# Wide attention with its heads on row halves of the array, sums per query and values beside each tile of keys

### Which function is being tuned?

```python
q = x_n @ Wq                                     # (B, 1024, 16*64)
k, v = split(concat([x_n, ctx_n], 1) @ Wkv)      # (B, 1101, 16*64)
weight = einsum('bhld,bhnd->bhln', q * scale, k * scale)
weight = where(full_mask, weight, neg)           # masks context rows only
out = einsum('bhln,bhnd->bhld', softmax(weight), v)
x = x + out.reshape(B, 1024, 1024) @ Wout        # then experts, narrow attention, quantised FFN
```

### What was edited?

Each head's 64 dimensions stay on their own row half. Scores take four terms of 64 rows per head (high by high, high by low, low by high, and a row of ones by the maxima), the two heads alternating. The products for the maxima alternate the heads too. q and k are written straight to their operands, without staging and DMA copies. The sums come with queries on partitions (one column per tile of 128), eight reciprocals replace 512 columns of them, and each head's output projection is scaled in VectorE's addition. The order of a unit is written out in one list. The low parts of the weights are split ahead by GpSimd in the value phase, and the context's mask is applied by overwriting masked rows of the context with the first row of `x_n`.

```diff
-def side_jobs(j):
-    m = [("max", i) for i in range(16)]
-    k = [("k", i) for i in range(3)]
-    c0, c1, out0, out1 = ("cmax", 0), ("cmax", 1), ("out", 0), ("out", 1)
-    q, turn, total = ("q", (j + 2) % UNITS), ("turn", 0), ("sum", 0)
-    if j % 2 == 0:
-        return [(m[0:2], m[2:3]), (m[3:5], [k[0]]), (m[5:7], [total]), (m[7:8], []), (m[8:9], [k[1], m[9]]),
-                (m[10:12], [m[12], k[2]]), (m[13:16], [c0, c1]), ([turn, q], []), ([out0], [out1])]
...
+SIDE = ("max", "cmax", "q", "k", "turn", "sum", "out")
+PAIRED = ("max", "cmax", "out")
+def unit_order(j):
+    m = [("max", i) for i in range(16)]
+    s, v = [("s", t) for t in range(NKT)], [("v", t) for t in range(NKT)]
+    k = [[("k", i)] if j % 2 == 0 else [] for i in range(3)]
+    out = [("out", i) for i in range(4)]
+    return [s[0], s[1], *m[0:2], v[0], s[2], *m[2:4], *k[0], v[1], s[3], *m[4:6], ("sum", 0), v[2],
+            s[4], *m[6:8], v[3], s[5], *m[8:10], *k[1], v[4], s[6], *out[0:2], *m[10:12], *k[2], v[5],
+            s[7], *m[12:14], *out[2:4], v[6], s[8], *m[14:16], ("cmax", 0), ("cmax", 1), v[7],
+            ("q", (j + 2) % UNITS), ("turn", 0), v[8]]
...
                 if kind == "max":
+                    head, tile, half = i % 2, i // 4, i // 2 % 2
...
+                elif kind == "sum":
+                    nc.vector.reciprocal(o_inv[:, :], bank[:, 0:8]).then_inc(side_done, 1)
                 elif kind == "out":
-                    tile = i
-                    dst = x[:, tile:tile + 2, :].rearrange("p t d -> p (t d)")
-                    nc.vector.tensor_tensor(dst, bank[:, :], dst, ALU.add).then_inc(side_done, 1)
+                    tile, head, local = i
+                    dve.wait_ge(side_done, n)
+                    for at in range(2):
+                        last = nc.vector.scalar_tensor_tensor(
+                            out=x[:, tile + at, :], in0=bank[:, at * D:(at + 1) * D],
+                            scalar=o_inv[:, 4 * head + local + at:4 * head + local + at + 1],
+                            in1=x[:, tile + at, :], op0=ALU.mult, op1=ALU.add)
+                    last.then_inc(side_done, 1)
...
                 elif kind == "max":
-                    h, tile = i // 8, (i // 2) % 4
-                    last = pe.matmul(bank[:, :], q1[unit % 2][h][:, tile * P:(tile + 1) * P],
-                                     k1[kslot][h][:, (i % 2) * TB:(i % 2 + 1) * TB], start=True, stop=True)
+                    rows, tile, half = rows_of[i % 2], i // 4, i // 2 % 2
+                    last = pe.matmul(bank[:, :], qh[unit % 2][rows, tile * P:(tile + 1) * P],
+                                     kh[kslot][rows, half * TB:(half + 1) * TB], start=True, stop=True)
                 elif kind == "cmax":
-                    pe.matmul(bank[:, 0:4 * CP], onesr[0:1, :], mrow[0:1, b, :, :].rearrange("o t c -> o (t c)"),
-                              start=True, stop=True, skip_group_check=True)
+                    rows = rows_of[i]
...
                     for h in range(2):
-                        last = pe.matmul(bank[rows_of[h], :], ones[:, :], acc[pslot][:, h, :], start=True, stop=True)
+                        for tile in range(4):
+                            at = 4 * h + tile
+                            last = pe.matmul(bank[:, at:at + 1], acc[pslot][:, h, tile * P:(tile + 1) * P], ones[:, :],
+                                             start=(at == 0), stop=True, skip_group_check=True)
                 elif kind == "out":
-                    pe.wait_ge(norm_done, units + (1 + 1))
+                    pe.wait_ge(o_copied, units + 1)
+                    rows = rows_of[i % 2]
                     for tile in range(2):
-                        last = pe.matmul(bank[:, tile * D:(tile + 1) * D],
-                                         o_norm[:, (2 * i + tile) * P:(2 * i + tile + 1) * P],
-                                         wo[:, ds(pslot, 1), :], start=(tile == 0), stop=True, skip_group_check=True)
+                        local = 2 * (i // 2) + tile
+                        last = pe.matmul(bank[:, tile * D:(tile + 1) * D], o_raw[rows, local * P:(local + 1) * P],
+                                         wop[rows, :], start=(tile == 0), stop=True, skip_group_check=True)
...
             def scores(j, t):
                 rows = P if t < NKT - 1 else CP - 1
                 dst = sc[(j * NKT + t) % 2]
-                for h in range(2):
-                    for m, (kk, qq) in enumerate(((k1, q1), (k2, q2))):
-                        last = pe.matmul(dst[0:rows, h, :], kk[j // 2][h][:, t * P:t * P + rows], qq[j % 2][h][:, :],
-                                         start=(m == 0), stop=(m == 1))
+                k_h, k_l, q_h, q_l, q_m = kh[j // 2], kl[j // 2], qh[j % 2], ql[j % 2], qm[j % 2]
+                keys = slice(t * P, t * P + rows)
+                terms = ((k_h, keys, q_h), (k_h, keys, q_l), (k_l, keys, q_h), (onesr, slice(0, rows), q_m))
+                for m, (kk, cols, qq) in enumerate(terms):
+                    for h in range(2):
+                        last = pe.matmul(dst[0:rows, h, :], kk[rows_of[h], cols], qq[rows_of[h], :],
+                                         start=(m == 0), stop=(m == 3))
                 last.then_inc(sc_ready, 1)
...
+                    def bank_free(n):
+                        last, pairs_ago = user_before(n)
+                        pe.wait_ge(side_done, p * JOBS + (PRO + last + 1 - JOBS * pairs_ago))
+
+                    def side_job(kind, i, n):
+                        bank_free(n)
+                        if kind in PAIRED and i % 2 == 0:
+                            bank_free(n + 1)
...
                     pe.wait_ge(row_in, u * 32 + 32)
```

More of the change, by code:

```diff
@@ L305, in _ @@
                 sp.wait_ge(stored[i], 16 * (TILES // 2))
+        @block.gpsimd
+        def _(pool):
+            pool.wait_ge(wqk_in, 16 * 4)
+            for s in range(2):
+                nc.gpsimd.tensor_copy(whigh[:, :, s, :], wraw[:, :, s, :]).then_inc(qk_high, 1)
+                pool.wait_ge(qk_high, s + 1)
+                nc.gpsimd.tensor_tensor(wrest[:, :, s, :], wraw[:, :, s, :], f32(whigh[:, :, s, :]), ALU.subtract)
         @block.vector
@@ L427, in attention_phase @@
+def attention_phase(nc, wraw, wrest, par_in, wout, mask, mask_cols, yh, yl, ctx_h, ctx_l, v_dram, x, ident):
+    orders = [unit_order(j) for j in range(UNITS)]
+    plan = [[job for job in order if job[0] in SIDE] for order in orders]
+    flat = [job for unit in plan for job in unit]
     JOBS = len(flat)
[L428 to L432, removed]
+    first_job = [sum(len(unit) for unit in plan[:j]) for j in range(UNITS)]
+    prologue = ([("q", 0)] + [("k", i) for i in range(3)] + [("max", i) for i in range(16)]
+                + [("cmax", 0), ("cmax", 1), ("turn", 0), ("q", 1)])
@@ L433, in attention_phase @@
     PRO = len(prologue)
-    on_dve = [sum(kind != "sum" for kind, _ in flat[:n]) for n in range(JOBS + 1)]
-    DVE_JOBS = on_dve[JOBS]
-    sums = [n for n, (kind, _) in enumerate(flat) if kind == "sum"]
+    last_out = [max(first_job[j] + n for n, (kind, _) in enumerate(plan[j]) if kind == "out") for j in range(UNITS)]
     SPLITS = sum(kind in "qk" for kind, _ in flat)
     PRO_SPLITS = sum(kind in "qk" for kind, _ in prologue)
-    splits = [("q" if kind == "q" else "k") for kind, _ in prologue + flat if kind in "qk"]
@@ L462, in attention_phase @@
         wl = al.sb("wl", [P, KT, 2, P], F32R)
-        wo = al.sb("wo", [P, PAIRS + 1, D])
+        wo = al.sb("wo", [P, PAIRS, D])
+        wop = al.sb("wop", [P, D])
         KW = S + CP
[L467 to L470, removed]
+        qh, ql, qm = ([al.sb(f"{n}{s}", [P, TB], F32R) for s in range(2)] for n in ("qh", "ql", "qm"))
+        kh, kl = ([al.sb(f"{n}{s}", [P, KW], F32R) for s in range(2)] for n in ("kh", "kl"))
         v = [al.sb(f"v{b}", [P, NKT, P]) for b in range(B)]
@@ L532, in row_of_maxima @@
                 for h in range(2):
-                    sp.dma_start(f32(q2[slot][h][DH:DH + 1, :]).rearrange("o (t p) -> o t p", p=P),
+                    sp.dma_start(f32(qm[slot][h * DH:h * DH + 1, :]).rearrange("o (t p) -> o t p", p=P),
                                  f32(maxrow[4 * h:4 * h + 4, :])).then_inc(row_in, 16)
[L536 to L541, removed]
-                for h in range(2):
[L543 to L554, removed]
@@ L556, in _ @@
             load_values(0, 0)
             load_values(1, 0)
[L558 to L563, removed]
+            sp.dma_start(wo[:, :, :], wout.rearrange("(n p) d -> p n d", p=P)).then_inc(wo_in, 16)
+            sp.wait_ge(qm_zero, 2)
@@ L565, in pair @@
+            row_of_maxima(PRO - 2, 0)
             def pair(p, last):
-                n = h = 0
+                n = 0
                 for j in range(UNITS):
[L568 to L574, removed]
+                    for kind, i in plan[j]:
+                        if kind == "turn":
```

(131 more changed lines are left out.)

166 lines of the change are left out of this document (46 added, 120 removed).

### What did one profiled run look like?

How to read it: one execution, slowest core, us unless ns; L and a number is a source line. 1 busy time by engine, 2 the same in 40 slices (tenths; PEclk the granted TensorE clock), 3 DMA queues, 4 the chain that set the end, 5 groups by cost and what they waited for, 6 DMA issues and landing times. The chain is left out here.

```text
span 1717.7 us, 22022 instructions
## 1 busy us (share of the span) xinstructions
PE 1452.5 (85%) x6801; PEld 877.0 (51%) x6801; DVE 1070.5 (62%) x1682; ACT 692.5 (40%) x912; POOL 754.6 (44%) x340
## 2 busy tenths in 40 slices
PE   3958999999999999999999999988997666688008
PEld 2834545555455455555455555545765545467008
DVE  5244565565665665665655656654687698576875
ACT  4412333333334333333333333325454433348654
POOL 2014566565665665665655656652100332102450
PEclk9968999999999999999999999997998888889558
DMA  3452223223213213213222222213101100000001
GB/s 134 192 130 57 51 58 74 53 52 88 51 40 89 50 40 89 50 44 85 57 51 71 68 52 59 57 38 122 44 1 34 52 1 1 1 0 0 0 0 50
DMA packets 77680, 93.82 MB, mean 55 GB/s; under 512 B 16064, under 2 KB 48172, under 8 KB 77638
## 3 DMA queue, kind: packets, MB, share of 16 engines
q1 hardware_dynamic: 77638, 93.28, 20.4%
HBM read 26.47 MB, written 11.12 MB: 22 GB/s over the span
## 5 line engine op out<-in xcount | busy, mean ns | idle before, releaser
L622 POOL TENSOR_TENSOR att_acc<-att_acc,att_probs 128x1024 f32<-128x1024 f32 (+1 forms) x224 | 542.3, 2421 | 228.8 <-ACT att_probs L671 157.9
L723 DVE TENSOR_REDUCE att_mx<-att_side 128x1 f32<-128x512 f32 x528 | 339.9, 680 | 138.8 <-PE att_side L833 138.8
L671 ACT ACTIVATE att_probs<-att_sc 128x1024 f32<-128x1024 f32 x256 | 259.0, 1024 | 356.2 <-PE att_sc L863 352.3
L863 PE MATMUL att_sc<-att_q,att_k 128*128 128x512 f32 (+1 forms) x1152 | 325.9, 409 | 2.9 <-DMA att_q<-att_maxrow 2.9
L871 PE MATMUL att_po<-att_probs,att_v 128*64 128x512 f32 (+1 forms) x1152 | 310.7, 618 | 0.0
L863 PEld LDWEIGHTS att_sc<-att_q,att_k 128*128 128x128 f32 (+1 forms) x1152 | 203.6, 185 | 95.0 <-issue 29.2
L833 PE MATMUL att_side<-att_k,att_q 128*128 128x512 f32 x528 | 204.1, 435 | 34.2 <-DMA att_q<-att_stage 18.0
L833 PEld LDWEIGHTS att_side<-att_k,att_q 128*128 128x128 f32 x528 | 97.2, 191 | 156.9 <-DVE att_mx L723 77.4
L617 POOL TENSOR_TENSOR att_acc<-att_probs 128x1024 f32<-128x1024 f32 x32 | 76.0, 2376 | 203.4 <-ACT att_probs L671 203.4
L753 DVE RECIPROCAL att_o_inv<-att_side 128x128 f32<-128x128 f32 x132 | 116.1, 922 | 31.5 <-PE att_side L849 31.5
L746 DVE TENSOR_TENSOR att_stage<-att_side,att_stage 128x512 fp32r<-128x512 f32 (+1 forms) x85 | 51.1, 601 | 129.5 <-ACT att_stage L647 129.5
(11 more groups left out here) (303 smaller groups left out, 2292.0 us busy)
## 6 DMA issues: line engine op xcount, KB each, us to landing
att_k<-att_stage SPq DMA_DIRECT2D x204, 128.0 KB, 2.3
att_q<-att_stage SPq DMA_DIRECT2D x68, 256.0 KB, 3.9
att_q<-att_stage SPq DMA_DIRECT2D x68, 128.0 KB, 3.7
v_scratch<-val_vs SPq DMA_DIRECT2D x16, 512.0 KB
att_v<-v_scratch SPq DMA_DIRECT2D x16, 512.0 KB
moe_raw<-w_upT SPq DMA_DIRECT2D x2, 1408.0 KB
res_x<-x SPq DMA_DIRECT2D x4, 512.0 KB, 6.0
moe_raw<-w_downT SPq DMA_DIRECT2D x2, 1024.0 KB
```

Of the source, the lines that this page charges most:

```text
L622: nc.gpsimd.tensor_tensor(a[0:rows, :, :], a[0:rows, :, :], slot[0:rows, :, :], ALU.add).then_inc(acc_done, 1)
L671: nc.scalar.activation(dst, src, ACT.Exp).then_inc(exp_done, 1)
L723: nc.vector.tensor_reduce(mx[:, i // 2, i % 2:i % 2 + 1], bank[:, :], AX.X, ALU.max).then_inc(side_done, 1)
L863: last = pe.matmul(dst[0:rows, h, :], kk[j // 2][h][:, t * P:t * P + rows], qq[j % 2][h][:, :], start=(m == 0), stop=(m == 1))
```

### What were the times without the change?

| | |
|---|---|
| time, median of 3 | 1717.3 us |
| the profiled execution: its own time, its span | 1719.72 us, 1717.7 us |
| busy over the span | PE 1452.5 us (85%), DVE 1070.5, ACT 692.5, POOL 754.6 |
| busy in the stretch 500 to 733 us (inside the attention; matmuls are modelled to their ends) | PE 228.57 of 233 us, DVE 143.26, ACT 86.11, POOL 144.87, granted clock 1.00 |
| values L871, 1152 matmul records | 310.7 us busy, mean 618 ns |
| scores L863, 1152 records of two f32 shapes | 325.9 us busy, mean 409 ns |
| products for the maxima L833, 528 records | 204.1 us busy, mean 435 ns |
| output projection L853, 264 records | 76.1 us busy, mean 413 ns |
| reciprocals L753 on DVE, 132 | 116.1 us busy, mean 922 ns |

### What did the forecast say?

TensorE was taken to bound the attention; its changed work and waits summed to about +2.3 us in each of 32 units, +75 us, less some 10 us in the prologue, giving 1780 us, range 1700 to 1850.

### Did it help?

The kernel now needs 10.4% more time.

The changed kernel takes 1896.6 us (median of 4 runs, 1892.8 to 1898.95) against 1717.31 us before it: ratio 1.1043, 95% interval 1.1024 to 1.1062. It is slower by 179 us, and lies above the predicted range. PE is TensorE, DVE VectorE, ACT ScalarE, POOL GpSimd; a unit is one of the attention's 32 rounds.

A forecast was written before the change was run, and what follows sets the result against it.

The forecast's parts named there:

- the stretches ahead of the loop: Prologue before the attention's 32 units: forecast to save some 10 us in all.
- the wait for the row of maxima: End of each unit: only the last values follow the turn, so PE stands about 3 us.
- its sum of PE's new time and waits: Attention loop: PE's changed work and waits together add about +2.3 us a unit, +75 us in 32 units.
- TensorE bounds the attention: Attention: TensorE busy 228.57 of 233 us, so savings in DMA copies, 512-column reciprocals and staging were already hidden.
- The waits for copied q and k: Each unit: PE's waits for the copied operands go, about 0.6 us saved.
- Score matmuls on row halves: Scores: eight 64-row matmuls replace four of 128 rows; about 0, up to +1 us in nine tiles.
- The products for the maxima: Each unit: 16 products at 0.32 us each become eight pairs, about -2.4 us.
- the context's maxima: Each unit: two mask products are lost, -0.7 us.
- The four output jobs: Output projection: two jobs become four, tiles on the same half hardly overlap; 2.3 becomes about 3.6 us, +1.3.
- The sums: Each unit: sixteen one-column records, each paying its weight load, take some 2 us instead of 1, +1.

### Why was the prediction wrong?

A unit is one of the 32 rounds of the attention (512 queries of one batch for one pair of heads). Its time is split here into TensorE's work at full clock, its idle time, and what it lost by running at half clock, worked out from windows of half a microsecond of each trace.

The main cause: the change made TensorE's work shorter, by 1.60 us a unit (30.98 to 29.38), but the order of work written with it made TensorE wait 4.9 us more in each of 32 units, and the waits, with a run of one-column matmuls, dropped its clock from 2.4 to 1.2 GHz, which cost another 2.9 us. That is 6.24 us a unit, 200 us; the stretches ahead of the loop (13.8 us, where the prediction had some 10) and behind it (6.5 us) gave 20 us back, and 179 us were measured. Of this the prediction had the wait for the row of maxima, about 3 us a unit. The step that failed is its sum of PE's new time and waits: it put at nothing, without a reason, TensorE's waits for side banks that VectorE had yet to empty (2.7 us a unit measured) and the half clock (2.9 us). With the same matmuls and only the order of the side jobs changed the kernel took 1674.1 us (ratio to the kernel before 0.9772), 222 us less than the change as it stood.

Point by point:

- *TensorE bounds the attention, and what VectorE and the DMA copies save is hidden.* Right: VectorE's busy time fell by 79 us and the DMA traffic by 55 MB over the span, and the time rose.
- *Only the last values follow the turn, so PE stands about 3 us for the row of maxima in each unit.* Right: 2.86 us in the unit looked at, 88 us in all. Putting the turn ahead of q left 0.3 us of it. The waits for copied q and k that it took off, about 0.6 us a unit, were there before (18.0 us in 31 waits) and are gone.
- *Score matmuls on row halves cost nothing or up to 1 us a unit.* Right: a tile took 1.04 us before and after in the rows compared. Over all nine tiles, added up from start to start, the scores took 9.0 us a unit before and 9.4 in the kernel with the order mended and 64-column sums, 0.4 more.
- *The products for the maxima save 2.4 us a unit, the context's maxima 0.7.* Right for the first (5.1 to 2.75 us by the same reckoning), low for the second (1.7 to 0.6).
- *The four output jobs would cost 1.3 us a unit more, since matmuls on the same half stand in a row.* Wrong: eight took 1.13 us, as four did before. With the scores ordered in fours by head a unit took the same time as with alternating ones (30.78 and 30.74 us), so runs on one half do overlap with the next run on the other.
- *The sums go from 1 to 2 us.* Their own time was right (1.95 us), their effect was not: see the clock.
- *The side jobs fit their banks as before.* This was never written down, and is the first of the two terms that failed. The prediction counted PE's work and one wait; it did not follow the three banks through the new list. Two-bank jobs stand directly behind each other there (outputs before maxima, maxima before outputs, maxima before the context's maxima), and PE waited for VectorE 0.86, 0.78 and 0.78 us in each unit, and 0.48 us more where keys are made. With these jobs apart the waits were gone, and the kernel took 1768.2 us instead of 1896.6.
- *The clock.* This is the second. The sum took TensorE's times at the full clock. The granted clock was 1.00 in the loop before, and 0.89 to 0.93 in the stretches of it after; it fell to half behind the row's wait, behind the bank waits and behind the sums. Cost: 2.93 us a unit, 94 us. The row halves are not its cause: the kernel before, with its 128-row scores and only its turn made late, waited 4.5 us a unit, saw the clock fall in every unit and took 1898.95 us (one run); and the kernel with row halves, no long wait and 64-column sums ran its loop at 1.00. The sums are one cause: in the kernel without long waits the clock still fell 14 times in the loop with one-column sums, and not once with 64-column sums, 1674.1 and 1659.2 us.

The sum forecast +2.3 us a unit. Of the 3.9 us missing, 2.9 are the clock and 2.7 the bank waits, less 1.3 for outputs that cost no more than before and 0.4 in small terms. The 1.3 us for outputs, too dear by all of it, hid part of what was left out.

The two mends share little (the run with both also moved the outputs behind the turn): the turn alone took 3.58 us off a unit, the jobs apart 3.97, and both 7.10. All kernels with row-half scores have nearly the same work at full clock, 29.4 to 29.6 us a unit:

| us per unit | unit | work | idle | clock | kernel's time |
|---|---|---|---|---|---|
| before the change | 31.60 | 30.98 | 0.62 | 0.00 | 1717.3 |
| the change | 37.84 | 29.38 | 5.53 | 2.93 | 1896.6 |
| turn ahead of q | 34.26 | 29.63 | 3.31 | 1.32 | 1782.1 |
| two-bank jobs apart | 33.87 | 29.45 | 2.98 | 1.45 | 1768.2 |
| both | 30.74 | 29.37 | 0.66 | 0.71 | 1674.1 |
| both, 64-column sums | 30.15 | 29.49 | 0.66 | 0.00 | 1659.2 |
| before, turn made late (one run) | 37.54 | 30.56 | 4.54 | 2.44 | 1898.95 |

The traces say where the falls lie. From 145 us on the clock of the changed kernel fell 50 times: 25 times within 1.5 us of the end of the wait for the row (2.8 us), 16 times within 1.5 us of the end of a run of sums, and 9 times within 3 us behind the first bank wait of a unit (0.86 us, then 0.48). With the turn ahead of q, which left 0.3 us of the row's wait, 15 of 21 falls came behind those two bank waits and 6 behind sums; with the jobs apart, where only the row's wait was left, 16 of 24 came at it and 8 behind sums. So falls came here where no single wait reached 1 us, and a wait of 2.8 us did not bring one each time.

What stays open: why one such place is followed by a fall and the next is not, and no run measured the shortest wait that does it.

### What carries over to other kernels?

When a change rewrites the order of work around the bounding engine, follow each shared buffer through the new list, job by job, with the time that its reader takes to empty it: two jobs that take two of three banks each should not stand next to each other, which cost 0.78 to 0.86 us each time here. Price a wait of TensorE at more than its length where the trace has a clock of 1.00 to lose: here 5.5 us of waits and one run of tiny matmuls cost 2.9 us more at half clock. And when a change is slower, split its time into work, waits and clock before giving it up: here the arithmetic was 5% cheaper, and only the order of the jobs and one run of tiny matmuls hid it.

### What did the runs show of the hardware?

- The granted clock fell to 0.50 in a stretch where PE's records were busy without a gap, behind sixteen matmuls of one column (1.95 us); in 14 of the loop's runs of sums it did so. With 64 columns each the run took 2.00 us and the fall did not come.
- The granted clock also fell at waits: in each unit from 145 us on of the kernel before with its turn made late, which waits 4.5 us for a DMA. The Trainium skill, TensorE: Matmul & The Clock Gate, section HAM oscillation, describes TensorE falling to half clock in each round of a loop that waits for a DMA. That run's trace agrees. Two bank waits of 0.86 and 0.48 us next to each other were followed by falls too, 15 in the 31 units of the kernel with the turn ahead of q.
- After a fall the half clock lasted 3.5 to 4 us in 44 of the changed kernel's 50 cases (620 to 624 us is one) and about 7 us in six (603.5 to 610.5 us is one); with the 4.5 us waits of the late turn it lasted 6.5 to 7 us in 30 of 31.
- Two groups of four 64-row matmuls on different row halves ran at once although the program has one group behind the other: a tile's eight took 1.05 us, against 1.04 alternating (one run).
